# Causal mask of the row maxima on VectorE, and their scores in 32-row tiles, for three of eight batches

### Which function is being tuned?

```python
scores = jnp.einsum('bhtd,bhsd->bhts', q3, k3) * scale + geo_bias
scores = jnp.where(causal, scores, -jnp.inf)
attn = jax.nn.softmax(scores, axis=-1)
out = jnp.einsum('bhts,bhsd->bhtd', attn, v)          # then @ wo, plus x
...
shared = new_gelu(xf @ Wfc_s + bfc_s) @ Wproj_s + bproj_s
topk_p, topk_i = jax.lax.top_k(softmax(xf @ Wr), 2)   # normalized to a gate
routed = sum(gate[:, e] * (new_gelu(xf @ Wfc[e] + bfc[e]) @ Wproj[e] + bproj[e]) for e in range(8))
return x + shared + routed                            # xf is the layer norm of x
```

### What was edited?

In batches 5 to 7 the mask of the maxima is added by VectorE, in the instruction that takes the maximum, one for each head and tile size; the mask matmuls of these batches go. Their scores are computed in the units of step E: four heads of 512 columns in four banks, four heads of 384 and 128 columns in four banks, both in 32-row tiles, and four heads of 256 columns in two banks in full rows. The lists of steps of all engines are new. To make room for a mask of 512 columns, three tiles used at the start are laid into a tile used late.

```diff
+ROW_BATCHES = (5, 6, 7)
+RUNITS = [(4,), (3, 1), (2,)]
+RPARTS = [(0, (0, 1)), (0, (2, 3)), (1, (0, 1)), (1, (2, 3)), (2, (0, 1, 2, 3))]
...
-    E.0.2@6 E.0.0@42 M.0.12@6 TM.0.1@0 E.0.1@24 M.0.23@7 M.1.5@6 M.0.15@2 M.0.17@0 E.0.5@4 M.0.19@2 M.1.11@6
...
+    YB.0.4@4 M.7.14@2 XT.0.4@5 H.5.1@0 HB.0.6@1 YB.0.5@4 HB.0.7@7 TP.6.1@5 H.5.2@6 YB.0.6@4 YB.0.7@4 HB.0.8@5
...
+def banks_of(kind, b, n, place):
+
+    if kind == "M" and b in ROW_BATCHES and n % NU < 2:
+        return [(at + k, 2 * (n % NU) + m) for m, at in enumerate(halves(place)) for k in range(2)]
+    if kind == "M" and b in ROW_BATCHES:
+        return [(place, len(RPARTS) - 1), (place + 1, len(RPARTS) - 1)]
...
-        future = sb("future", [P, P], BF16)
+        causal = sb("causal", [P, T], BF16)
+        future = causal[:, T - P:T]
...
-        dirs_all = sb("dirs_all", [P, H * QD])
+        got = sb("got", [P, 2, 2, NT // 2, C])
+        got_flat = got[:].rearrange("p h k j c -> p (h k j c)")
+        dirs_all = got_flat[:, C:C + H * QD]
...
+            def take_masked_maxima(b, n):
+
+                g, (unit, heads) = n // NU, RPARTS[n % NU]
+                dve.wait_ge(m_scores, nth("M", b, NU * g + unit))
+                if (b, n) in OPENS_MAXIMA:
+                    dve.wait_ge(m_parts, nth("PT", b - 1, g))
+                place, at = PLACE["M", b, NU * g + unit], 0
+                for tiles in RUNITS[unit]:
+                    for r in heads:
+                        if unit < 2:
+                            src = one(halves(place)[r // 2] + r % 2)[:, at:at + P * tiles]
+                        else:
+                            src = unit_view(place, 2)[:, r, :]
+                        ins = dve.tensor_tensor_reduce(out=src, in0=src, in1=causal[:, T - P * tiles:T],
+                                                       scale=-1.0, scalar=-NEG, op0=ALU.add, op1=ALU.min,
+                                                       accum_out=negmax[:, g, 0, tiles - 1, r:r + 1])
+                    at += P * tiles
+                ins.then_inc(m_taken, 1)
...
+            def row_max_scores(b, n, place):
+
+                g, tiles = n // NU, RUNITS[n % NU]
+                pe.wait_ge(kpad_loaded[key_place(b, g)], times_padded(b, g // 2))
+                pe.wait_ge(qst_ready, nth("QE", b, g // 2))
+                keys, queries = kpad[:, key_place(b, g), g % 2], qst[:, key_place(b, g), g % 2]
+                if tiles == (2,):
+                    dst = unit_view(place, 2)
+                    for r in range(R):
+                        ins = mm(dst[:, r, :], queries[:, P:2 * P], keys[:, r, 0:2 * P],
+                                 start=opens_bank(2, r), stop=True, skip_group_check=True)
+                else:
+                    at = 0
+                    for t in tiles:
+                        for r in range(R):
+                            rows = slice(W * r, W * r + W)
+                            ins = mm(one(halves(place)[r // 2] + r % 2)[:, at:at + P * t], queries[rows, P * t - P:P * t],
+                                     keys[rows, r, 0:P * t], start=(at == 0), stop=True, skip_group_check=True)
+                        at += P * t
+                ins.then_inc(m_scores, 1)
...
             def wait_taken(unit):
 
                 kind, b, n, part = unit
-                if kind == "M":
+                if kind == "M" and b in ROW_BATCHES:
+                    pe.wait_ge(m_taken, nth("MX", b, n // NU * NU + part))
+                elif kind == "M":
                     pe.wait_ge(m_taken, nth("MX", b, n))
```

More of the change, by code:

```diff
@@ L133 @@
-    XT.2.6@7 YB.2.11@6 CM.2.8@4 HB.2.12@7 CM.2.9@4 CM.2.10@4 XT.2.7@5 CM.2.11@4 HB.2.13@7 HB.2.14@6 YB.2.12@5
-    YB.2.13@5 YB.2.14@7 CM.2.12@4 CM.2.13@4 CM.2.14@4
+    BT.0.0@0 T1.0.0@1 QKV.0.0@1 QKV.0.1@2 T1.1.0@3 TK.0.0@2 QKV.1.1@3 TQ.0.1@0 QKV.1.0@1 TK.0.1@2 TQ.0.0@4
+    T1.2.0@5 M.0.5@4 M.0.1@6 M.0.4@2 M.0.2@0 M.0.11@5 M.0.0@6 M.0.23@4 M.0.18@0 TK.1.1@5 M.0.17@2 TK.1.0@3
+    M.0.15@0 M.0.12@4 M.0.14@2 M.0.9@0 QKV.2.1@6 QKV.2.0@7 T1.3.0@0 M.0.10@2 TQ.1.0@1 M.0.3@0 M.0.8@6 M.0.7@0
+    M.0.6@2 TQ.1.1@6 M.1.5@7 TM.0.0@0 M.1.3@2 TK.2.0@1 M.1.11@6 TM.0.1@0 E.0.2@0 M.0.13@6 M.1.7@2 E.0.5@0
@@ new lines @@
+    M.0.20@4 E.0.1@6 M.0.21@4 M.0.16@6 M.1.0@2 E.0.0@40 M.0.22@6 M.1.8@0 M.1.10@2 TM.0.2@4 PV.0.0@5 E.0.4@20
+    M.0.19@6 TP.0.0@4 E.0.8@2 M.1.2@6 E.0.3@40 M.1.4@2 M.1.6@6 M.1.1@4 M.1.9@0 TM.0.3@2 PV.0.1@3 E.0.7@6
+    M.1.23@2 TP.0.1@3 M.1.20@4 E.0.11@0 TQ.2.1@2 M.1.17@3 TQ.2.0@6 M.1.21@4 M.1.13@0 TK.2.1@7 M.1.22@2 M.1.18@4
+    E.0.6@6 M.1.16@2 M.1.19@0 E.0.9@64 PV.0.2@2 E.0.10@4 TM.1.1@3 TM.1.0@6 TP.0.2@7 M.1.15@2 E.1.2@0 M.1.14@6
+    M.1.12@4 E.1.1@2 PV.0.3@6 M.2.7@4 M.2.5@7 QKV.3.0@6 QKV.3.1@0 T1.4.0@1 E.1.5@2 TP.0.3@7 M.2.6@4 M.2.11@6
@@ new lines @@
+    E.1.0@2 TM.1.2@7 M.2.1@2 TO.0.0@7 M.2.8@4 M.2.3@0 PJ.0.0@6 E.1.4@42 PV.1.0@7 E.1.3@20 M.2.2@4 M.2.4@6
+    M.2.10@0 TP.1.0@4 E.1.8@2 TM.1.3@5 TK.3.1@6 TK.3.0@7 M.2.9@0 M.2.0@2 M.2.17@5 T2.0.0@4 M.2.18@0 M.2.23@7
+    H.0.1@6 RL.0.0@4 M.2.13@2 M.2.22@0 H.0.0@7 PV.1.1@6 H.0.2@0 TQ.3.1@1 M.2.19@4 H.0.3@0 E.1.7@62 TP.1.1@1
+    RK.0.0@4 Y.0.0@0 Y.0.1@0 E.1.11@4 TQ.3.0@1 M.2.20@2 Y.0.3@0 E.1.6@46 M.2.12@2 Y.0.2@0 M.2.15@4 TM.2.0@1
+    E.1.9@62 M.2.16@0 E.1.10@42 M.2.21@6 M.2.14@0 TM.2.1@4 PV.1.2@5 E.2.1@26 E.2.2@0 TP.1.2@4 M.3.11@5 M.3.3@2
@@ new lines @@
+    M.3.5@4 M.3.7@0 PV.1.3@5 M.3.10@6 QKV.4.0@4 E.2.0@2 QKV.4.1@5 M.3.8@6 M.3.9@2 T1.5.0@4 E.2.5@0 M.3.6@6
+    TM.2.2@4 PV.2.0@2 E.2.4@60 TP.1.3@3 M.3.1@4 TO.1.0@2 TP.2.0@3 E.2.3@60 TM.2.3@4 PJ.1.0@5 E.2.8@2 M.3.0@0
+    TK.4.0@4 M.3.2@6 M.3.4@2 TK.4.1@5 PV.2.1@4 M.3.15@0 E.2.6@26 TP.2.1@5 M.3.23@4 M.3.14@0 TQ.4.0@5 M.3.19@2
+    TQ.4.1@4 E.2.11@6 M.3.12@0 M.3.17@5 T2.1.0@4 M.3.13@2 E.2.7@6 RL.1.0@4 H.1.1@5 H.1.0@4 H.1.2@6 H.1.3@7
+    PV.2.2@5 E.2.9@20 RK.1.0@4 M.3.20@6 Y.1.0@5 Y.1.2@5 TM.3.0@4 M.3.21@6 Y.1.1@5 E.2.10@2 TM.3.1@4 Y.1.3@5
@@ new lines @@
+    M.3.16@6 M.3.18@0 E.3.2@2 M.3.22@4 TP.2.2@6 PV.2.3@7 E.3.1@2 M.4.3@4 TP.2.3@6 M.4.5@7 E.3.5@0 M.4.4@4
+    QKV.5.1@7 E.3.0@2 QKV.5.0@6 T1.6.0@4 M.4.11@5 TM.3.2@7 TO.2.0@2 M.4.10@0 PJ.2.0@6 M.4.6@2 E.3.3@4 M.4.7@6
+    M.4.9@4 PV.3.0@2 M.4.2@0 E.3.4@64 TP.3.0@3 TM.3.3@2 M.4.8@0 E.3.8@4 M.4.1@2 TK.5.0@6 M.4.0@0 TK.5.1@7
+    E.3.6@24 T2.2.0@6 M.4.12@0 M.4.17@2 RL.2.0@3 M.4.18@4 TQ.5.1@6 M.4.20@0 H.2.0@7 M.4.13@2 H.2.1@6 PV.3.1@4
+    RK.2.0@5 H.2.3@7 H.2.2@6 M.4.21@2 TQ.5.0@7 M.4.16@4 Y.2.0@6 E.3.7@20 TM.4.0@7 M.4.15@4 Y.2.2@6 TP.3.1@7
@@ new lines @@
+    E.3.11@4 M.4.19@2 Y.2.3@6 M.4.23@7 E.3.10@40 M.4.14@2 Y.2.1@6 M.4.22@4 E.3.9@2 PV.3.2@7 E.4.0@4 TM.4.1@6
+    E.4.2@2 TP.3.2@7 PV.3.3@6 E.4.4@4 M.5.8@2 QKV.6.0@7 TP.3.3@6 QKV.6.1@0 E.4.5@2 TO.3.0@1 T1.7.0@6 M.5.2@4
+    E.4.3@62 TM.4.3@0 PJ.3.0@1 E.4.1@42 TM.4.2@0 M.5.0@6 TK.6.1@4 TK.6.0@5 PV.4.1@2 M.5.1@60 TQ.6.0@3 PV.4.0@5
+    E.4.6@26 TP.4.1@4 M.5.20@0 TP.4.0@5 M.5.14@6 T2.3.0@4 E.4.11@2 E.4.8@0 RL.3.0@4 E.4.7@26 TM.5.0@5 H.3.3@4
+    H.3.0@5 M.5.7@60 H.3.1@2 H.3.2@3 PV.4.2@4 RK.3.0@5 E.5.2@6 M.5.6@2 TQ.6.1@4 Y.3.0@5 Y.3.3@5 M.5.13@60
@@ new lines @@
+    Y.3.1@5 Y.3.2@5 E.4.9@2 TP.4.2@4 M.5.12@26 E.4.10@4 TM.5.1@2 E.5.1@64 M.5.18@20 M.5.19@4 M.6.2@6 PV.4.3@2
+    E.5.5@0 QKV.7.1@3 TP.4.3@2 E.5.3@64 QKV.7.0@0 TO.4.0@1 M.6.8@6 E.5.4@42 PJ.4.0@1 TM.5.3@0 E.5.0@64 TM.5.2@1
+    TK.7.1@0 TK.7.0@6 M.6.0@42 PV.5.1@1 E.5.11@6 M.6.1@24 PV.5.0@0 E.5.6@46 T2.4.0@1 M.6.20@2 TP.5.0@0 E.5.8@4
+    RL.4.0@1 M.6.14@2 TQ.7.0@0 H.4.3@1 H.4.0@4 H.4.1@5 TP.5.1@0 H.4.2@2 E.5.7@46 TM.6.0@1 CT.0.0@3 RK.4.0@2
+    Y.4.0@0 Y.4.2@0 Y.4.1@0 E.5.10@46 Y.4.3@0 PV.5.2@6 E.5.9@24 TP.5.2@7 E.6.2@0 M.6.7@62 E.6.0@4 E.6.1@42
@@ new lines @@
+    XT.0.1@6 M.6.6@60 TQ.7.1@4 HB.0.2@5 M.6.13@2 PV.5.3@4 YB.0.2@5 TM.6.1@4 TP.5.3@2 M.7.8@6 E.6.5@0 PV.6.0@4
+    E.6.4@62 M.7.2@0 TO.5.0@4 TP.6.0@6 XT.0.0@7 E.6.3@20 PJ.5.0@6 HB.0.1@4 HB.0.0@7 M.6.12@20 PV.6.1@6 XT.0.2@4
+    YB.0.0@7 HB.0.3@4 XT.0.3@6 TM.6.2@2 YB.0.1@7 T2.5.0@6 YB.0.3@5 HB.0.4@4 RL.5.0@5 HB.0.5@7 E.6.8@0 H.5.3@6
+    YB.0.4@4 M.7.14@2 XT.0.4@5 H.5.1@0 HB.0.6@1 YB.0.5@4 HB.0.7@7 TP.6.1@5 H.5.2@6 YB.0.6@4 YB.0.7@4 HB.0.8@5
+    M.6.18@20 HB.0.9@4 XT.0.6@7 YB.0.8@6 RK.5.0@7 XT.0.5@5 YB.0.9@6 M.6.19@2 H.5.0@4 HB.0.10@5 HB.0.11@7 Y.5.0@4
@@ new lines @@
+    E.6.6@2 YB.0.10@5 TM.6.3@6 YB.0.11@5 E.6.11@6 Y.5.3@4 E.6.9@2 HB.0.13@5 XT.0.7@6 HB.0.12@7 XT.0.8@6 M.7.20@0
+    Y.5.1@4 HB.0.14@6 M.7.18@2 YB.0.12@7 HB.0.15@5 YB.0.13@7 HB.0.16@6 YB.0.14@5 HB.0.17@7 E.6.10@2 Y.5.2@4
+    XT.0.10@6 YB.0.15@5 YB.0.16@4 XT.0.9@5 YB.0.17@4 E.6.7@26 HB.0.19@5 HB.0.18@4 M.7.19@60 PV.6.3@2 PV.6.2@3
+    M.7.6@6 XT.0.11@2 YB.0.18@5 YB.0.19@5 HB.0.20@3 M.7.7@60 HB.0.21@4 XT.0.12@5 TP.6.3@2 YB.0.20@3 TP.6.2@5
+    YB.0.21@3 HB.0.22@4 HB.0.23@5 M.7.1@60 XT.0.13@2 YB.0.22@3 HB.0.24@4 TO.6.0@2 YB.0.23@3 M.7.0@6 YB.0.24@5
@@ new lines @@
+    PJ.6.0@4 HB.0.27@0 HB.0.25@1 HB.0.26@4 XT.0.15@0 TM.7.1@6 XT.0.14@7 YB.0.25@5 TM.7.0@6 YB.0.26@7 HB.0.29@6
+    M.7.13@2 HB.0.28@4 YB.0.27@7 T2.6.0@6 E.7.5@0 YB.0.28@5 RL.6.0@4 XT.0.16@6 E.7.2@2 YB.0.29@5 H.6.2@4
```

(79 more changed lines are left out.)

223 lines of the change are left out of this document (51 added, 172 removed).

### Where does the old version spend its time?

The page is one execution under the profiler, slowest core; times in us unless marked ns, Lnnn a source line. Parts: engine busy times, 40 slices in busy tenths (PEclk is TensorE's granted clock), DMA queues, the critical chain, the costliest instruction groups (busy, mean ns, idle before and its releaser), DMA issues.

```text
span 602.2 us, 15820 instructions
## 1 busy us (share of the span) xinstructions
PE 553.6 (92%) x5318; PEld 421.1 (70%) x5318; DVE 439.3 (73%) x1147; ACT 389.3 (65%) x687; POOL 326.2 (54%) x434
## 2 busy tenths in 40 slices
...
GB/s 183 46 100 83 261 181 178 4 28 22 69 131 10 196 80 24 146 38 45 19 140 200 200 246 251 261 237 250 237 207 295 235 207 257 253 308 269 294 306 110
DMA packets 62429, 99.48 MB, mean 165 GB/s; under 512 B 9020, under 2 KB 47840, under 8 KB 61920
## 3 DMA queue, kind: packets, MB, share of 16 engines
...
...
## 4 chain that ended last, share of the span: by engine, by line
PE 63%; DVE 16%; issue 7%; ACT 5%; DMA 4%; SPq 3%; POOL 2%; DVEq 0%; POOLq 0%; ACTq 0%
PE banks L1423 11%; PE banks L1510 9%; PE banks L1502 9%; PE banks L1382 8%; PE banks L1333 7%; DVE negmax L1062 6%; PE banks L1480 4%; PE banks L1384 3%; PE banks L1485 3%; PE banks L1404 2%; ACT probs L920 2%; PE banks L1352 2%; DMA xblk<-xs 2%; PE banks L1396 2%; PE banks L1442 1%
## 5 line engine op out<-in xcount | busy, mean ns | idle before, releaser
L1062 DVE TENSOR_REDUCE negmax<-banks 128x2 f32<-128x768 f32 (+3 forms) x192 | 193.3, 1039 | 35.9 <-PE banks L1384 35.4
L920 ACT ACTIVATE probs<-banks 128x1024 f32<-128x1024 f32 x160 | 154.7, 1026 | 28.7 <-PE banks L1404 19.8
L789 POOL TENSOR_SCALAR_AFFINE_SELECT probs<-probs 128x512 f32<-128x512 f32 x128 | 78.5, 637 | 155.4 <-ACT probs L920 155.2
L958 ACT ACTIVATE hblk<-banks,wcur 128x128 f32<-128x128 f32 x340 | 94.8, 383 | 64.4 <-PE banks L1502 61.0
L1382 PE MATMUL banks<-kpad,qst 128*128 128x256 bf16 (+3 forms) x512 | 116.1, 303 | 6.5 <-DVE negmax L1062 2.4
L1384 PE MATMUL banks<-future,identb 128*128 128x128 bf16 x512 | 96.7, 221 | 0.0
L1502 PE MATMUL banks<-xblkT,wcur 128*128 128x128 f32 x680 | 89.9, 278 | 5.2 <-issue 3.5
L1510 PE MATMUL banks<-wcur,hblk 128*128 128x128 f32 x680 | 90.1, 278 | 0.7 <-ACT hblk L958 0.7
L1502 PEld LDWEIGHTS banks<-xblkT,wcur 128*128 128x128 f32 x680 | 82.0, 192 | 10.5 <-issue 6.2
L1510 PEld LDWEIGHTS banks<-wcur,hblk 128*128 128x128 f32 x680 | 82.1, 192 | 4.5 <-issue 3.5
L813 POOL DMA_INDIRECT xs<-x2n,row x64 | 64.3, 1004 | 36.8 <-DVE row L1145 21.2
...
## 6 DMA issues: line engine op xcount, KB each, us to landing
...
```

Source lines behind the costliest of these rows:

```text
L789: pool.affine_select(out=v, in_=v, compare_op=ALU.is_ge, fill=0.0, base=0, pattern=[[0, R], [1, P]], channel_multiplier=-1).then_inc(maske ...
L920: nc.scalar.activation(probs[:, g % 2, heads[0]:heads[-1] + 1, at:at + P * sum(EUNITS[unit])], src, ACT.Exp).then_inc(exp_done, 1)
L958: ins = nc.scalar.activation(hblk[:, k % 3, q, :], one(PLACE["HB", g, s])[:, P * q:P * q + P], ACT.Gelu_apprx_tanh, bias=wcur[:, k % NW, 2 ...
L1062: dve.tensor_reduce(negmax[:, g, 0, tiles - 1, heads[0]:heads[-1] + 1], unit_view(PLACE["M", b, n], tiles), AX.X, ALU.max, negate=True).th ...
```

### What were the times without the change?

| | before |
|---|---|
| median of 3 runs | 604.01 us |
| lowest to highest | 603.37 to 604.07 us |
| profiled execution, span | 602.2 us |
| TensorE busy | 553.6 us (92%) |
| VectorE busy | 439.3 us (73%) |
| ScalarE busy | 389.3 us (65%) |
| GpSimd busy | 326.2 us (54%) |
| chain that ended last | TensorE 63%, VectorE 16%, issue 7%, ScalarE 5%, DMA 4% |

### What happened to the run time?

The edit cost 4.1% of the run time.

The changed kernel takes 629.92 us (median of 4 runs, 624.71 to 633.86), the kernel before 604.04 us in the same comparison: 1.041 times as long, with a 95% interval of 1.0365 to 1.045. It is slower. The profiled execution has a span of 628.3 us.

A forecast was written before the change was run, and what follows sets the result against it. TensorE was taken to bound the kernel from 250 to 475 us. Removing its work saves about 24 us there, a third is lost to VectorE and DMA, 15 us are kept: 589 us, range 577 to 602 us.

The forecast's parts named there:

- allowance for waits: 250 to 475 us: a third of TensorE's saving counted as lost to VectorE waits and the rising DMA share, 15 us kept.
- TensorE's pace between 250 and 475 us: TensorE bounds the kernel there, busy 216 of 225 us at a granted clock of 0.99, while VectorE works 142 us.
- TensorE's saving: Maxima of batches 5 to 7: a group falls from 3.1 to 1.1 us, twelve groups save about 24 us.
- VectorE's price: Maxima of batches 5 to 7: a group rises from about 6.1 to 7.8 us, 20 us more over twelve groups.
- The way named for the other side: New VectorE instruction costs about 1 us at any length; VectorE gets some 120 us more, time near 625 us; slower 0.14.

### Why was the prediction wrong?

**The main cause is the new order of work, which the forecast gave no price.** The forecast was 589 us, 577 to 602; the changed kernel took 629.9 us. With the new lists of steps and the old arithmetic (full-row scores, mask matmuls, plain reductions) the kernel took 638.6 us: 34.8 us more than the 603.9 us of the kernel before. Adding the new arithmetic brought it to 629.9 us. In the old lists, with pairs of heads in row tiles and the masked maxima, the kernel took 608.6 us.

| | old arithmetic | new arithmetic |
|---|---|---|
| old lists | 603.9 us | 608.6 us (pairs of heads) |
| new lists | 638.6 us | 629.9 us |

The sum had a term for TensorE, one for VectorE and an allowance for waits, and none for the order: it took TensorE's pace between 250 and 475 us, busy 216 of 225 us, as a property of the work. In the changed kernel it is busy 198 of these 225 us, at a granted clock of 0.94 instead of 0.99. The traces show the loss before any changed score is computed, at 246 us. TensorE's weight loads, counted from the start, show where it stands:

| weight loads done by | 200 us | 300 us | 350 us | 550 us | 600 us | in all |
|---|---|---|---|---|---|---|
| old lists, old arithmetic (before) | 1,726 | 2,669 | 3,163 | 4,912 | 5,318 | 5,318 |
| new lists, old arithmetic | 1,646 | 2,618 | 2,956 | 4,763 | 5,046 | 5,318 |
| old lists, new arithmetic | 1,726 | 2,614 | 3,021 | 4,679 | 5,089 | 5,126 |
| new lists, new arithmetic (changed) | 1,646 | 2,572 | 2,892 | 4,622 | 4,916 | 5,126 |
| changed, bulk copies put back | 1,749 | 2,662 | 2,999 | 4,711 | 5,013 | 5,126 |

The loads don't all belong to matmuls of one length, so the table tells the stretches and not the microseconds. With the old arithmetic the new lists are 80 loads behind at 200 us, 51 at 300 us, 207 at 350 us, 149 at 550 us and 272 at 600 us: they lose before 200 us, between 300 and 350 us and after 550 us. The last two stretches hold TensorE's waits for the rows of expert blocks, 12.7 and 8.0 us in that kernel and 12.5 and 7.0 us in the changed one; in the kernel before none of these waits is over 1.2 us. The wider mask and the three tiles that were laid elsewhere to make room for it are not the cause of the first: with them and the old lists TensorE has done 1,726 loads by 200 us, as many as before. The grouping of the score units, four heads in four banks, came with the new lists; it can't act before 246 us, and no run separates it from the order of the steps behind that.

**One named part of it is the DMA queue's list.** Copies that clear the row buffers and fill the weight table stood ahead of the second half of batch 3's keys, and TensorE waited 6.9 us for them. Giving this queue the old list up to the keys of batch 6, which puts these copies back between the key loads, with no other list touched, took the kernel from 629.9 to 619.8 us. More than the stop came back. The clock may be part of it: in the 6 us from 164 us on, right behind the stop, the granted clock was 0.64, and in that edited kernel it is 1.00 over the first 200 us, where the changed kernel has 0.97.

**The rest, some 16 us over before and some 11 us over the old lists with the new arithmetic, is not settled.** A stop of TensorE at 322 us, 12.5 us for the rows of the first expert block, looked like it. Moving that block later moved the stop to batch 7's keys (637.5 us); moving those keys too, with the copies put back, broke it up into shorter waits and left 619.8 us. The traces point to the other stop, near 550 us. With the copies put back TensorE has done 4,711 loads by 550 us, against 4,679 in the old lists with the new arithmetic, and 5,013 against 5,089 by 600 us. Up to 555 us it waits 6.8 us for the rows of an expert block (first row), and from 540 to 580 us it works 28.65 us at a granted clock of 0.83 (second row), where the old lists with the new arithmetic have 38.50 us at 1.00 (third row):

```profile
PE banks L1345 <- DMA xblk<-xs: 6.8, 1, 6.8
540.00:580.00 40.00, 28.65 (x201) 27.35 (x201) 20.68 (x58) 10.37 (x32) 21.64 (x22) 0.83 0.63 192
540.00:580.00 40.00, 38.50 (x337) 37.69 (x336) 28.65 (x69) 17.53 (x60) 22.19 (x23) 1.00 0.92 296
```

That is about as much as is missing, but it isn't shown to be the cause: no run took this stop away alone. Putting batch 7's last attention steps ahead of six expert blocks did away with it (longest such wait there 0.4 us) and made a stop of 7.3 us before it; the kernel took 648.4 us.

**TensorE's saving was right in kind, too large in size.** The forecast said 24 us, of which 15 kept. A group of four heads was expected to fall from 3.1 to 1.1 us. A unit of four heads takes 0.32 us as foreseen, but the eight matmuls on either side of it take some 0.1 us more (0.99 us against 0.89), so by estimate a group comes to some 1.5 us with two such units, and twelve groups save 19 us. TensorE's busy time fell by 15.1 us between the old and the new arithmetic in the same lists (554.3 to 539.2, at mean granted clocks of 0.965 and 0.954), and the kernel by 8.7 us. The Trainium skill, "TensorEngine Tiling (Array Packing)", "Key Properties", says that a change of the tiling mode drains TensorE; the 0.1 us on either side agrees.

**VectorE's price was nearly right.** The forecast added 20 us of VectorE; 14.0 us were measured in the new lists (429.9 to 443.9) and 18.5 us in the old ones (439.3 to 457.8). With the mask left out of the maxima, and so the old reductions back, the kernel took 624.1 us: by the medians VectorE's dearer work cost 5.8 us of the time, which is not clear of the noise. In the old lists, where pairs of heads saved TensorE only 10.1 us, the sum came out as a loss of 4.8 us. There VectorE was already busy 43.7 of 50 us where batch 5's maxima are taken, and came to 48.2; that this is where the saving went was not isolated.

**The way named for the other side ended near the measured time for the wrong reason.** It priced VectorE's new instruction at 1 us whatever its length, some 120 us of VectorE in all, and so came to 625 us. The instruction takes 721 ns for 512 columns and 330 ns for 128, overlapped with the next.
